# Half-width TensorE tiles, a later weight load, a shorter softplus and a new instruction order in an 8-core Mamba2-plus-FFN kernel

## The chip, the cores and the metric

The kernel runs on all 8 cores of one Trainium2 chip. The cores share no data: each computes two of the 16 sequences. The time is the device time in microseconds of the slowest core, and lower is better. The cores form two dies, 0 to 3 and 4 to 7.

## The reference

A block of a Mamba2 layer and a feed-forward layer with ternary weights, in float32. Cut to what matters:

```python
def mamba2(x):                            # x: (16, 512, 256)
    z, xBC, dt = split(x @ in_proj_w.T)   # 512, 768 and 8 columns
    xBC = silu(causal_conv(xBC, conv_w, taps=4) + conv_b)
    xs, B, C = split(xBC)                 # 512, 128, 128; xs is 8 heads of 64
    dt = softplus(dt + dt_bias)
    S_t = exp(dt * A) * S_{t-1} + (xs * dt) outer B_t    # per head
    y_t = S_t C_t + D * xs
    y = rmsnorm(y * silu(z)) * norm_w
    return y @ out_proj_w.T
h = layernorm(x)
x = x + layernorm(h + mamba2(h))
h = gelu(layernorm(x) @ ternary(W1).T + b1)
x = x + layernorm(layernorm(x) + h @ ternary(W2).T + b2)
```

## The kernel before

A core holds 1024 tokens in 8 tiles of 128 (`t` = 0 to 7, four to a sequence) and in 4 units of two tiles (`n` = 0 to 3). The stages are: the first layer norm and its transpose (`ln1`, `u`, `uT`, with a high part `uT hi` copied by ScalarE and a low part `uT lo` subtracted by VectorE); the input projection for the convolution in 12 groups `q` (`conv in`, six channel groups for each sequence); the four taps of the convolution (`tap0`, `tap1` on ScalarE, `taps` on VectorE, `add tap1` on GpSimd) and `silu`; the gate's projection `z` and `z silu`; the projection for dt (`dt in`, `dt copy`, `dt`) and the softplus chain; then the scan in chunks. Step `conv in` i from 3 on is group i - 3; steps 0 to 2 are the first halves of the first three groups. For each tile the scan has `B and G`, two `diff` matmuls whose exponentials are `decay`, the product `mix` with the masked G, the matmuls `intra` inside a chunk, `inter` and `state` between chunks, then `y`, `gate`, `gateT`, `project`. The last stage, by units, is the feed-forward layer (`u2`, `u2T`, `up`, `gelu`, `hidden hi`, `hidden lo`, `down`) and its layer norms.

Each engine runs its own queue, written out by hand: one table `ORDER` of (step, number) pairs gives the order, and each engine's block takes from it the steps that are its own. Nothing reorders them afterwards; semaphores hold an instruction until its inputs are there and its buffer is free. So a step that waits holds all that is behind it on its engine.

Names and places that the text uses:

- `pC` is three PSUM banks of the convolution, `pY` a fourth, which the fourth group uses and later the output of `intra`. `pZ` holds `z` and later the projection. `pT` is for transposes, `pE` for `dt in`, `diff` and `state`, `pG` for dt, `B and G` and `inter`. A `conv in` step waits until the taps of the last group in its bank are done. A `z` step waits until `z silu` has emptied `pZ`.
- L1377, `intra`: for each of the 8 heads one float32 matmul, 128 rows by 128 stationary columns of `R`, 64 moving columns of `xtok`. A float32 matmul shows in the trace as two pairs of weight load and matmul.
- L768 to L794, the softplus on VectorE, 16 small instructions on 128x64 elements, each waiting for the one before. Instruction 3 needs `softplus exp` on ScalarE (L1097, L1099), which needs instruction 2.
- L1026 is ScalarE's table load. `use(...)` issues one where the step's table is not the one loaded: exponential and logarithm are one table, silu another, gelu a third.
- L1032 and L568, `wdt hi` and `wdt lo`, split the weights of dt. `wdt hi` waits for their load.
- L843 and L845, steps `w1` and `w2`, make the ternary weights on VectorE. L859 and L861, step `b2`, split a bias.
- L579 is `w lo` on GpSimd, the third of which (`w lo` 2) is for the weights of z. L1465, `warm`, is a matmul whose result nobody uses.

Of the kernel before, what the change touches and what calls it, by code (L numbers as in the profile page):

```python
# [8 lines left out]
ALU = mybir.AluOpType  # L9
# [21 lines left out]
SP_STEPS = 16  # L31
# [6 lines left out]
    ("a log", 0), ("wdt hi", 0), ("uT hi", 0), ("tap1", 10), ("w hi", 0), ("uT hi", 1), ("tap1", 11),  # L38
    ("ln1 pow", 0), ("ln1 pow", 1), ("w hi", 1), ("w hi", 2), ("warm", 0), ("x state", 7), ("w lo", 0),
    ("scale state", 7), ("scale state", 0), ("scale state", 3), ("w lo", 1), ("tap0", 0), ("tap1", 0), ("tap0", 1),  # L40
# [3 lines left out]
    ("tap0", 4), ("store", 1), ("tap0", 5), ("ln1 pow", 2), ("add inter", 4), ("softplus exp", 0), ("u", 1),  # L44
    ("uT", 0), ("z silu", 2), ("inter", 0), ("silu", 0), ("silu", 1), ("silu", 2), ("uT lo", 1), ("wdt lo", 0),
    ("silu", 3), ("mask", 0), ("z silu", 3), ("ln1", 2), ("ln1", 3), ("u", 2), ("x state", 3), ("taps", 0),
    ("state", 3), ("uT lo", 2), ("u", 3), ("tap1", 6), ("silu", 4), ("b2", 0), ("uT lo", 3), ("silu", 5),
    ("tap1", 7), ("warm", 4), ("warm", 5), ("warm", 6), ("taps", 1), ("z silu", 4), ("softplus", 0), ("uT", 1),
    ("store", 0), ("conv in", 0), ("store", 2), ("tap0", 6), ("log dt", 0), ("tap0", 7), ("softplus", 1),
    ("softplus", 2), ("taps", 2), ("softplus", 3), ("x token", 0), ("softplus", 4), ("softplus", 5),  # L50
    ("softplus", 6), ("softplus", 7), ("sum exps", 0), ("ln1 pow", 3), ("softplus", 8), ("softplus", 9),
    ("wout scale", 0), ("softplus", 10), ("softplus", 11), ("softplus", 12), ("softplus", 13), ("softplus", 14),
    ("softplus", 15), ("conv in", 1), ("step decay", 0), ("dt floor", 0), ("x token", 1), ("wout lo", 0), ("w1", 0),
    ("taps", 3), ("split sums", 0), ("abs sum", 1), ("state", 7), ("dt decay", 0), ("inter decay", 4),
    ("split sums", 1), ("diff lhs", 0), ("w2", 0), ("mix", 0), ("tap1", 8), ("inter decay", 0), ("conv in", 2),
    ("conv in", 3), ("conv in", 4), ("conv in", 5), ("conv in", 6), ("new state", 0), ("warm", 7), ("taps", 4),
    ("inter decay", 1), ("decay", 0), ("y", 0), ("scale state", 4), ("scale state", 1), ("add tap1", 11), ("z", 0),
    ("mix", 1), ("gate", 0), ("taps", 5), ("new state", 1), ("y", 1), ("gate lo", 0), ("diff lhs", 1),
    ("inter decay", 2), ("uT", 2), ("decay", 1), ("decay", 2), ("scale state", 2), ("add tap1", 0), ("B G copy", 0),
# [59 lines left out]
def build(nc, x, w_dt, w_x, w_z, w_out, w1, w2, cols, rows, b2, out):  # L119
# [30 lines left out]
    with ExitStack() as ctx:  # L150
# [337 lines left out]
        def _(sy):  # L488
            def load(dst, src, done):
                sy.dma_start(dst, src).then_inc(done, 16)  # L490
# [3 lines left out]

            load_x(0)
            load_x(1)
            load(wdt_f[:], w_dt, w_ld["wdt"])
            load(wx_f[:, 0:3], w_x[:, 0:3], w_ld["wx0"])
            load(wx_f[:, 3:6], w_x[:, 3:6], w_ld["wx1"])
            load(wz_f[:], w_z, w_ld["wz"])  # L500
# [1013 lines left out]
```

## Time and profile before

| | us |
|---|---|
| median of three runs | 151.03 (150.67 to 152.75) |
| the profiled execution, device time | 151.22 |
| its span, first to last instruction, slowest core (core 5) | 149.4 |
| spans of the eight cores | 147.2 to 149.4 |
| TensorE busy, share of the span | 129.1, 86% |
| VectorE busy | 117.4, 79% |
| ScalarE busy | 105.4, 71% |
| GpSimd busy | 99.8, 67% |

The profiled execution's own time is 1.8 us over its span, and 0.2 us over the median. An engine's busy share is an average over stages with different limits; windows of time and the chain of work that ended last tell which engine a stage waits for.

### The profile page before, as it was taken

How to read it: one execution, taken by the hardware profiler on the slowest of the kernel's cores; microseconds unless marked ns; L12 is line 12 of the kernel's file. 1: busy time of each engine (PE TensorE's matmuls, PEld its weight loads, DVE VectorE, ACT ScalarE, POOL GpSimd, SP SyncE). 2: the span in 40 equal slices, each digit the busy share in tenths (PEclk: the TensorE clock that was granted, in tenths of full speed). 3: DMA queues.
4: the chain of work that ended last, by engine and by line, in shares of the span. 5: the costliest groups of instructions: out<-in, count | busy, mean ns of one | idle time of the engine just before them, and what ended most of it. 6: DMA issues, size and time to landing. Idle time of an engine off the chain costs nothing.

```text
span 149.4 us, 2739 instructions; the slowest of 8 cores (147.2 to 149.4 us)
## 1 busy us (share of the span) xinstructions
PE 129.1 (86%) x825; PEld 109.1 (73%) x825; DVE 117.4 (79%) x257; ACT 105.4 (71%) x200; POOL 99.8 (67%) x129
## 2 busy tenths in 40 slices
PE   0877999999775899999999999999999999699730
PEld 0646858676564678776897898798999999598720
DVE  0354598898987999999798999999978888455952
ACT  2115999999989689899975555873957965946600
POOL 8216995699069279799999999669655767626010
PEclk9999999999999699999999999999999999999998
DMA  2899930000000000000000000000000020200202
GB/s 54 193 275 328 323 156 22 0 2 0 2 2 0 0 0 4 0 0 0 4 0 0 2 7 0 0 0 0 4 0 0 0 75 2 70 0 7 70 0 70
DMA packets 3554, 6.25 MB, mean 42 GB/s; under 512 B 722, under 2 KB 2772, under 8 KB 3284
## 3 DMA queue, kind: packets, MB, share of 16 engines
q1 hardware_dynamic: 3248, 6.04, 12.7%
q8 instruction: 7, 0.11, 0.3%
q10 hardware_dynamic: 292, 0.04, 0.3%
q14 instruction: 7, 0.06, 0.1%
HBM read 5.03 MB, written 1.05 MB: 41 GB/s over the span
## 4 chain that ended last, share of the span: by engine, by line
PE 51%; ACT 16%; issue 12%; DMA 8%; POOL 4%; DVE 4%; SPq 1%; POOLq 1%; DVEq 0%; ACTq 0%
PE pY L1377 9%; DMA wz_f<-w_z 8%; PE pZ L1403 8%; PE pC L1425 6%; PE pT L1230 5%; PE pC L1454 4%; PE pE L1386 4%; PE pG L1366 4%; ACT L1026 3%; ACT xbc L1081 3%; PE pZ L1302 3%; PE pE L1335 3%; ACT acc L1071 3%; PE pC L1267 2%; ACT xbc L1087 2%
## 5 line engine op out<-in xcount | busy, mean ns | idle before, releaser
L1209 ACT ACTIVATE w_f<-pC,colp 128x256 f32<-128x256 f32 x32 | 13.2, 470 | 8.5 <-PE pC L1425 7.1
L753 DVE SCALAR_TENSOR_TENSOR acc<-pC,colp,acc 128x510 f32<-128x510 f32 (+2 forms) x24 | 16.5, 739 | 0.6 <-ACT acc L1071 0.4
L1425 PE MATMUL pC<-wz_hi,w_t 128*128 128x256 f32 x64 | 16.6, 296 | 0.1
L1377 PEld LDWEIGHTS pY<-xtok,R 128*128 128x128 f32 x128 | 15.2, 192 | 1.6 <-issue 1.2
L1425 PE MATMUL pC<-wz_lo,w_t 128*128 128x256 f32 x64 | 15.8, 282 | 0.0
L1377 PE MATMUL pY<-xtok,R 128*128 128x64 f32 x128 | 15.3, 272 | 0.0
L1026 ACT ACT_TABLE_LOAD x10 | 12.8, 1283 | 2.8 <-issue 2.6
L1454 PE MATMUL pC<-w_t,uTh 128*128 128x256 f32 x56 | 13.4, 280 | 0.0
L1454 PE MATMUL pC<-w_t,uTl 128*128 128x256 f32 x56 | 13.3, 278 | 0.0
L1137 ACT ACTIVATE R<-pE 128x512 f32<-128x512 f32 x16 | 9.6, 598 | 5.0 <-PE pE L1335 4.8
L1425 PEld LDWEIGHTS pC<-wz_hi,w_t 128*128 128x128 f32 x64 | 12.2, 190 | 1.2 <-issue 0.7
L599 POOL TENSOR_TENSOR acc<-acc,xbc 128x511 f32<-128x511 f32 x10 | 12.6, 1283 | 0.0
L1425 PEld LDWEIGHTS pC<-wz_lo,w_t 128*128 128x128 f32 x64 | 12.2, 191 | 0.2 <-issue 0.2
L542 POOL TENSOR_TENSOR rsf<-vef,mhalf 128x2 f32<-128x2 f32 x4 | 3.0, 750 | 13.4 <-DVE vef L719 13.4
L970 DVE TENSOR_TENSOR uTl<-w_f,uTh 128x512 fp32r<-128x512 f32 x10 | 8.3, 833 | 3.6 <-ACT uTh L1218 3.5
L658 POOL TENSOR_TENSOR wx_f<-wx_f 128x512 f32<-128x512 f32 x6 | 9.7, 1611 | 2.1 <-DVE wx_f L869 2.1
L877 DVE SCALAR_TENSOR_TENSOR R<-R,bg 128x1024 f32<-128x1024 f32 x8 | 10.0, 1248 | 1.0 <-ACT R L1137 0.8
L644 POOL TENSOR_TENSOR wx_f<-xtok,rowp 128x512 f32<-128x512 f32 x8 | 9.1, 1139 | 2.5 <-ACT xtok L1148 2.5
L1454 PEld LDWEIGHTS pC<-w_t,uTh 128*128 128x128 f32 x56 | 10.5, 188 | 0.2 <-POOL uTl L684 0.2
L1454 PEld LDWEIGHTS pC<-w_t,uTl 128*128 128x128 f32 x56 | 10.5, 188 | 0.1
L1267 PE MATMUL pC<-uTh,wx_hi 128*128 128x512 f32 (+1 forms) x28 | 10.4, 385 | 0.1
L684 POOL TENSOR_TENSOR uTl<-w_f,uTh 128x512 fp32r<-128x512 f32 x6 | 7.7, 1291 | 3.6 <-ACT uTh L1218 3.6
(196 smaller groups left out, 434.7 us busy)
## 6 DMA issues: line engine op xcount, KB each, us to landing
w_f<-w SPq DMA_DIRECT2D x2, 1024.0 KB, 15.8
X<-x SPq DMA_DIRECT2D x4, 256.0 KB, 10.2
out<-acc SPq DMA_DIRECT2D x8, 128.0 KB, 1.7
wx_f<-w_x SPq DMA_DIRECT2D x2, 384.0 KB, 9.9
wz_f<-w_z SPq DMA_DIRECT2D x1, 512.0 KB, 11.8
wout_f<-w_out SPq DMA_DIRECT2D x1, 512.0 KB, 15.4
b2f<-b ACTq DMA_DIRECT2D x2, 1.0 KB
colp<-cols ACTq DMA_DIRECT2D x1, 26.5 KB, 3.3
```

What stands on the lines that cost most here:

```text
L599: nc.gpsimd.tensor_tensor(acc[q % RING][:, 1:L], acc[q % RING][:, 1:L], xbc[q // CH][:, q % CH, 1:L], ALU.add).then_inc(tap1_added, 1)
L658: nc.gpsimd.tensor_tensor(xd[t % J][:], t1[:], xd[t % J][:], ALU.add).then_inc(yx_ready, 1)
L753: nc.vector.scalar_tensor_tensor(acc[q % RING][:, tap:L], conv_bank(q)[:, 0:L - tap], colp[:, w:w + 1], acc[q % RING][:, tap:L], ALU.mult, ...
L877: nc.vector.scalar_tensor_tensor(Rt, Rt, F32_MAX, bg[t % J][:, 1, :].unsqueeze(1).to_broadcast([P, NH, P]), ALU.min, ALU.mult).then_inc(mi ...
L1026: nc.scalar.preload_act_table_set(table)
L1137: nc.scalar.activation(R[:, t % TB, 4 * k:4 * k + 4, :], pE[:].rearrange("p (h t) -> p h t", h=4), ACT.Exp).then_inc(exp_half, 1)
L1209: nc.scalar.activation(hf[q % 2][:, c, :], pF[q % 2][:, c * HALF:(c + 1) * HALF], ACT.Gelu, bias=colp[:, m:m + 1]).then_inc(gelu_ready, 1)
L1267: nc.tensor.matmul(conv_bank(q)[:, half], wx_hi[:, m, c, :], part[:, c, cols], start=first, stop=False)
L1377: last = nc.tensor.matmul(pY[:, cols], R[:, t % TB, h, :], xtok[t % XTOKS][:, cols], start=True, stop=True)
L1403: last = nc.tensor.matmul(pP[:, j * DM:(j + 1) * DM], part[t % J][:, c, :], w[:, c, :], start=(c, k) == (0, 0), stop=(c, k) == (KI - 1, 2))
L1425: last = nc.tensor.matmul(pF[q % 2][:, c2 * HALF:(c2 + 1) * HALF], w1_t[:, c, m * P:(m + 1) * P], part[n % 2][:, c, :], start=(c, k) == (0 ...
L1454: last = nc.tensor.matmul(f_out(n, j), part[:, c, j * P:(j + 1) * P], w2_t[:, c, :], start=False, stop=(c, j) in last_of_bank and part is hl)
```

## The change

Four edits.

1. `intra` does each head in two halves: two matmuls with 64 stationary columns, whose results go to partitions 0 to 63 and 64 to 127 of the same bank. 16 matmuls of 64x64 stand for 8 of 128x64.
2. The load of `w_dt` moves on the queue from before the convolution's weights to behind those of z.
3. The softplus has 15 VectorE instructions: the first, a copy out of PSUM, now adds the bias as well, and the instruction that added it is gone. The wait for the bias rows moves to the first one, the wait for the last `warm` to the second.
4. A new table `ORDER`.

```diff
             load_x(0)
             load_x(1)
-            load(wdt_f[:], w_dt, w_ld["wdt"])
             load(wx_f[:, 0:3], w_x[:, 0:3], w_ld["wx0"])
             load(wx_f[:, 3:6], w_x[:, 3:6], w_ld["wx1"])
             load(wz_f[:], w_z, w_ld["wz"])
+            load(wdt_f[:], w_dt, w_ld["wdt"])
...
                 if n == 0:
                     dve.wait_ge(dt_ps, B)
+                    dve.wait_ge(w_ld["rows"], 16)
+                    op = nc.vector.tensor_tensor(rc, dt_ps_v[:, :, 0, :],
+                                                 rowp[:, DTB].unsqueeze(1).to_broadcast([P, T, NH]), ALU.add)
+                elif n == 1:
                     dve.wait_ge(warm_ps, WARMS)
-                    op = nc.vector.tensor_copy(rc, dt_ps_v[:, :, 0, :])
-                elif n == 1:
                     op = nc.vector.tensor_tensor(v, dt_ps_v[:, :, 1, :], rc, ALU.add)
                 elif n == 2:
-                    dve.wait_ge(w_ld["rows"], 16)
-                    op = nc.vector.tensor_tensor(v, v, rowp[:, DTB].unsqueeze(1).to_broadcast([P, T, NH]), ALU.add)
-                elif n == 3:
                     dve.wait_ge(sp_exp, 1)
...
-                act.wait_ge(sp_step, 3)
+                act.wait_ge(sp_step, 2)
...
                 for h in range(NH):
                     cols = slice(h * HD, (h + 1) * HD)
-                    last = nc.tensor.matmul(pY[:, cols], R[:, t % TB, h, :], xtok[t % XTOKS][:, cols],
-                                            start=True, stop=True)
+                    for half in (slice(0, P // 2), slice(P // 2, P)):
+                        last = nc.tensor.matmul(pY[half, cols], R[:, t % TB, h, half], xtok[t % XTOKS][:, cols],
+                                                start=True, stop=True)
...
-    ("a log", 0), ("wdt hi", 0), ("uT hi", 0), ("tap1", 10), ("w hi", 0), ("uT hi", 1), ("tap1", 11),
+    ("add tap1", 11), ("warm", 0), ("ln1", 0), ("x state", 7), ("uT hi", 0), ("store", 1), ("warm", 1),
```

What the new order does is shown at three places. Lines of the changed kernel are one lower than before in most functions.

TensorE, behind the third convolution group: before, the fourth group (into `pY`), the last `warm`, the first `z`, a transpose, and then `dt in`.

```order
L1285 MATMUL pY<-uTh,wx_lo 128x512 x2
L1465 MATMUL pE<-tri,ident 128x256
L1302 MATMUL pZ<-wz_hi,uTh 128x512
L1302 MATMUL pZ<-wz_lo,uTh 128x512
L1302 MATMUL pZ<-wz_hi,uTl 128x512
...
L1230 MATMUL pT<-ident,u 128x128 x4
L1248 MATMUL pE<-uTh,wdt 128x512
L1248 MATMUL pE<-uTl,wdt 128x512
```

And in the changed kernel:

```order
L1284 MATMUL pC<-uTh,wx_lo 128x512 x2
L1247 MATMUL pE<-uTh,wdt 128x512
L1247 MATMUL pE<-uTl,wdt 128x512
...
L1266 MATMUL pY<-uTh,wx_hi 128x512
L1266 MATMUL pY<-uTl,wx_hi 128x512
...
L1284 MATMUL pY<-uTh,wx_lo 128x512 x2
L1229 MATMUL pT<-ident,u 128x128 x4
L1255 MATMUL pG<-ident,xtok 128x16 x4
```

`dt in` 0 now stands ahead of the fourth convolution group, its transposes `dt` 0 (L1255) right behind that group, and the first `z` has moved behind the eighth group (`conv in` 10).

ScalarE, from the third group's taps to `softplus exp` (L1097 and L1099 before). `sz` is the output of `z silu`, L1026 a table load.

```order
L1081 ACTIVATE xbc0<-pY,colp 128x511
L1026 ACT_TABLE_LOAD
L1092 ACTIVATE sz<-pZ 128x512
L1060 CAST uTh<-pT 128x2x256
...
L1103 COPY xtok1<-pE 16x512
L1092 ACTIVATE sz<-pZ 128x512
L1071 ACTIVATE acc4<-pC0,colp 128x512
L1071 ACTIVATE acc5<-pC1,colp 128x512
L1026 ACT_TABLE_LOAD
L1097 ACTIVATE pE<-pE 128x64
```

And in the changed kernel:

```order
L1080 ACTIVATE xbc0<-pY,colp 128x511
L1059 CAST uTh<-pT 128x2x256
L1054 ACTIVATE R,absum<-w1_f 128x2048
...
L1102 COPY xtok1<-pE 16x512
L1044 CAST wout_hi<-wout_f 128x1024
L1070 ACTIVATE acc5<-pC1,colp 128x512
L1080 ACTIVATE xbc0<-pC1,colp 128x511
L1096 ACTIVATE pE<-pE 128x64
L1098 ACTIVATE pE<-pE 128x64
L1025 ACT_TABLE_LOAD
```

Two `z silu` and two table loads have left the stretch ahead of `softplus exp`; a table load now follows it.

TensorE, at the first `intra` (L1377), with `inter` 1 (L1366) ahead of it before:

```order
L1302 MATMUL pZ<-wz_hi,uTl 128x512
L1335 MATMUL pE<-drhs,dlhs 128x512
L1366 MATMUL pG<-S,xbc 128x512
L1377 MATMUL pY<-xtok,R 128x64 x8
L1335 MATMUL pE<-drhs,dlhs 128x512
```

And in the changed kernel:

```order
L1301 MATMUL pZ<-wz_hi,uTl 128x512
L1386 MATMUL pE<-wout_f,bg 128x512
L1377 MATMUL pY<-xtok,R 64x64 x16
L1334 MATMUL pE<-drhs,dlhs 128x512
L1365 MATMUL pG<-S,xbc 128x512
L1334 MATMUL pE<-drhs,dlhs 128x512
```

`inter` 1 now stands behind the first `intra`, and the `z` ahead of it is the sixth, where before it was the seventh.

Elsewhere: on GpSimd `w lo` 2 has moved from ahead of the third `ln1 pow` to behind `wout scale`; on VectorE `b2` has moved from between the transposes' low parts into the scan, ahead of `x1` 1; on ScalarE `uT hi` 0 stands first and `wdt hi` behind the first `tap0`; and in the last unit `u2` 3 stands ahead of `gelu` 11, where before it stood behind it.

## Rows read from the trace of the kernel before

**Rows 1.** The page of the slowest core: its span and its chain by line.

```profile
span 149.4 us, 2739 instructions; the slowest of 8 cores (147.2 to 149.4 us)
...
PE pY L1377 9%; DMA wz_f<-w_z 8%; PE pZ L1403 8%; PE pC L1425 6%; PE pT L1230 5%; PE pC L1454 4%; PE pE L1386 4%; PE pG L1366 4%; ACT L1026 3%; ACT xbc L1081 3%; PE pZ L1302 3%; PE pE L1335 3%; ACT acc L1071 3%; PE pC L1267 2%; ACT xbc L1087 2%
```

**Rows 2.** Busy time by windows, core 5: start, end, length, engines, clock, DMA.

```profile
28.50:35.00 6.50, 5.84 (x30) 4.30 (x30) 6.14 (x16) 6.41 (x11) 6.50 (x6) 1.00 0.00 1
41.50:49.50 8.00, 5.11 (x31) 3.94 (x30) 6.53 (x17) 7.22 (x15) 6.19 (x9) 1.00 0.00 1
57.20:108.00 50.80, 50.42 (x354) 43.08 (x353) 48.15 (x91) 38.31 (x78) 44.03 (x46) 1.00 0.00 1
108.00:122.60 14.60, 14.60 (x125) 14.53 (x124) 12.35 (x31) 10.52 (x25) 8.94 (x14) 1.00 0.06 19
```

**Rows 3.** Timeline of TensorE (PE) and its weight loads (PEld), first `intra`.

```profile
57.17 1.89 PE L1377 MATMUL pY<-xtok,R 128*128 128x64 f32 x16
58.93 0.47 PE L1335 MATMUL pE<-drhs,dlhs 128*128 128x512 f32 x1
...
57.17 1.75 PEld L1377 LDWEIGHTS pY<-xtok,R 128*128 128x128 f32 x15 [0.24 <-issue]
```

**Rows 4.** Timeline of TensorE's shortest pieces: `dt` 0 and `abs sums` 0.

```profile
28.18 0.40 PE L1248 MATMUL pE<-uTl,wdt 128*128 128x512 f32 x1
28.51 0.42 PE L1256 MATMUL pG<-ident,xtok 16*128 16x16 f32 x4
...
28.51 0.32 PEld L1256 LDWEIGHTS pG<-ident,xtok 16*128 16x128 f32 x4 [0.37 <-issue]
...
29.59 0.30 PEld L1341 LDWEIGHTS pT<-absum,ones 128*128 128x128 f32 x2
```

**Rows 5.** Timeline of ScalarE, from `wdt hi` to the table load behind `softplus exp`.

```profile
10.32 0.20 ACT L1032 CAST wdt<-wdt_f 128x16 fp32r<-128x16 f32 x1 [4.21 <-DMA wdt_f<-w_dt]
10.43 0.58 ACT L1060 CAST uTh<-pT 128x512 fp32r<-128x512 f32 x1
11.61 0.83 ACT L1041 CAST wx_hi<-wx_f 128x768 fp32r<-128x768 f32 x1 [0.60 <-DMA wx_f<-w_x]
...
20.46 1.28 ACT L1026 ACT_TABLE_LOAD   x1
21.75 0.60 ACT L1092 ACTIVATE sz<-pZ 128x512 f32<-128x512 f32 x1
...
31.02 1.28 ACT L1026 ACT_TABLE_LOAD   x1
32.31 0.21 ACT L1097 ACTIVATE pE<-pE 128x64 f32<-128x64 f32 x1
```

**Rows 6.** Timeline of VectorE, from the third layer norm to the first `mix`.

```profile
17.76 0.88 DVE L719 TENSOR_SCALAR ve<-mv 128x2 f32<-128x2 f32 x1
...
24.61 0.58 DVE L859 CAST b2r<-b2f 1x256 fp32r<-1x256 f32 x2
25.23 0.41 DVE L861 TENSOR_TENSOR b2r<-b2f,b2r 1x256 fp32r<-1x256 f32 x1
...
29.86 0.21 DVE L768 COPY sps<-pG 128x64 f32<-128x64 f32 x1
...
33.35 0.22 DVE L776 TENSOR_SCALAR pE<-pE 128x64 f32<-128x64 f32 x1
...
53.79 1.23 DVE L877 SCALAR_TENSOR_TENSOR R<-R,bg 128x1024 f32<-128x1024 f32 x1 [0.26 <-POOL bg L651]
```

**Rows 7.** Timeline of GpSimd: `w lo` 2.

```profile
16.20 2.41 POOL L579 TENSOR_TENSOR wz_lo<-wz_f,wz_hi 128x1024 fp32r<-128x1024 f32 x1
```

**Rows 8.** Windows from first `B and G` to first `intra`, cores 0 and 5; core 0's timeline.

```profile
49.07:56.34 7.27, 6.38 (x29) 4.20 (x28) 6.94 (x9) 6.57 (x11) 5.68 (x5) 1.00 0.01 2
...
49.76:57.17 7.41, 7.41 (x29) 5.49 (x28) 6.99 (x8) 5.88 (x10) 4.60 (x5) 0.79 0.01 2
...
55.17 0.48 PE L1335 MATMUL pE<-drhs,dlhs 128*128 128x512 f32 x1 [0.89 <-DVE S L918]
```

**Rows 9.** Timeline of ScalarE: `gelu` 10 and 11, then `u2` 3.

```profile
128.24 1.55 ACT L1209 ACTIVATE w_f<-pC,colp 128x256 f32<-128x256 f32 x4
...
130.17 1.11 ACT L1175 ACTIVATE w_f<-w_f,nm,rs 128x256 f32<-128x256 f32 x2
```

More of the change, by code:

```diff
@@ L766, in softplus @@
                     dve.wait_ge(dt_ps, B)
+                    dve.wait_ge(w_ld["rows"], 16)
+                    op = nc.vector.tensor_tensor(rc, dt_ps_v[:, :, 0, :],
+                                                 rowp[:, DTB].unsqueeze(1).to_broadcast([P, T, NH]), ALU.add)
+                elif n == 1:
                     dve.wait_ge(warm_ps, WARMS)
-                    op = nc.vector.tensor_copy(rc, dt_ps_v[:, :, 0, :])
-                elif n == 1:
                     op = nc.vector.tensor_tensor(v, dt_ps_v[:, :, 1, :], rc, ALU.add)
                 elif n == 2:
-                    dve.wait_ge(w_ld["rows"], 16)
-                    op = nc.vector.tensor_tensor(v, v, rowp[:, DTB].unsqueeze(1).to_broadcast([P, T, NH]), ALU.add)
-                elif n == 3:
                     dve.wait_ge(sp_exp, 1)
                     op = nc.vector.tensor_scalar(d, e, 2.0, None, ALU.add)
+                elif n == 3:
+                    op = nc.vector.reciprocal(rc, d)
                 elif n == 4:
-                    op = nc.vector.reciprocal(rc, d)
+                    op = nc.vector.tensor_tensor(z, e, rc, ALU.mult)
                 elif n == 5:
-                    op = nc.vector.tensor_tensor(z, e, rc, ALU.mult)
+                    op = nc.vector.tensor_copy(zs, z)
                 elif n == 6:
-                    op = nc.vector.tensor_copy(zs, z)
+                    op = nc.vector.tensor_tensor(qq, z, zs, ALU.mult)
                 elif n == 7:
-                    op = nc.vector.tensor_tensor(qq, z, zs, ALU.mult)
-                elif n == 8:
                     op = nc.vector.tensor_scalar(p, qq, 1.0 / 11, None, ALU.mult)
-                elif n < 13:
-                    op = nc.vector.scalar_tensor_tensor(p, p, 1.0 / (27 - 2 * n), qq, ALU.add, ALU.mult)
+                elif n < 12:
+                    op = nc.vector.scalar_tensor_tensor(p, p, 1.0 / (25 - 2 * n), qq, ALU.add, ALU.mult)
+                elif n == 12:
+                    op = nc.vector.scalar_tensor_tensor(pp, p, 1.0, z, ALU.add, ALU.mult)
                 elif n == 13:
-                    op = nc.vector.scalar_tensor_tensor(pp, p, 1.0, z, ALU.add, ALU.mult)
-                elif n == 14:
                     op = nc.vector.tensor_scalar(ds, v, 0.0, None, ALU.max)
```

145 lines of the change are left out of this document (70 added, 75 removed), and 11 rows, old and new, of the table ORDER.

## The prediction

> **What bounds the kernel now.** I read three views in this order: the windows, to see which engine each stage keeps busy; the chain of waits, to see whose work it is; and the timelines around what the change touches.
>
> The span falls into four parts. Until about 49 us no engine is full all the time. In 28.5 to 35.0 ScalarE is busy 6.41 of 6.50 us and TensorE 5.84; in 41.5 to 49.5 TensorE has only 5.11 of 8.00 [rows 2]. This part is a dependent sequence that goes through ScalarE and VectorE. From 57.2 to 108 TensorE is busy 50.42 of 50.80 us, and VectorE 48.15 [rows 2]: TensorE bounds, but VectorE has only 2.65 us of idle time in the whole stretch. From 108 to 122.6 TensorE is full. What is left, 27 us, is the dependent end of the last unit. The chain gives `intra` its largest share, 9% of the span [rows 1]: eight groups, all on the path.
>
> So two budgets decide: how much earlier the scan can start, and how much shorter TensorE's work in the scan becomes. VectorE's 2.65 us are a lid on the second.
>
> **Half tiles.** A group starts at 57.17 and the next matmul at 58.93, so it holds TensorE for 1.76 us [rows 3]. The 15 weight loads take 1.75 us with the last one whole (0.19), so one pair of load and matmul follows another every (1.75 - 0.19) / 14 = 0.111 us, and 16 pairs are 1.78. That pace belongs to the weight load: `abs sums`, with one moving column, has two 128-column loads at 0.30 - 0.19 = 0.11 as well [rows 4]. The change makes 32 pairs of half the width. No row shows a half-width pair. The nearest short pair is in `dt` 0, 16 rows by 128 columns: (0.32 - 0.14) / 3 = 0.061 us [rows 4]. The bounds for one pair of the changed kernel, in its share of time, are then 0.111 (the load doesn't get shorter) and half of 0.061 = 0.031 (two halves run side by side at the pace of the short pair). For 32 pairs that is 3.6 and 1.0 us.
>
> I choose between them thus. If the load takes half as long, a pair of the same half takes 0.056. The code issues both passes of one half, then both of the other. Two passes of a half can't overlap each other, but the second pass of one half can overlap the first of the next. Then a head costs two pair times of 0.056 and two steps between halves, which I put at half a pair, 0.028: 0.168 us against 0.223, and 8 heads cost 1.34.
>
> Entering and leaving a different shape costs something. At `dt` 0 the last matmul of `dt in` begins at 28.18 and, like its neighbours of 512 columns, holds the engine some 0.23 us; the next begins at 28.51 [rows 4], 0.10 late, and I take 0.08 more for leaving: 0.18 a group. A group is then 1.52 us, a saving of 0.24, and eight groups save 1.9. The ends are a saving of 8 x (1.76 - 1.0 - 0.18) = 4.6 us and a loss of 8 x (3.6 + 0.18 - 1.76) = 16 us.
>
> The row shows a load of 16 rows and 128 columns that is much faster than one of 128 rows and 128 columns. The Trainium skill (TensorE: Matmul & The Clock Gate, LDWEIGHTS) says that only the number of columns counts, not the rows. The trace disagrees for these two rows, 0.061 against 0.111. By the page's rule the half-width load takes half the time; by the row alone it might not get shorter at all, which is the upper bound above.
>
> The Trainium skill (TensorEngine Tiling (Array Packing), Key Properties) says that different tiles load and compute in parallel, and that a change of tiling mode drains the engine. By the first, 32 pairs cost as 16 at half length, about 0.9 us, a saving near the best end; the second speaks against the change at 16 switches, for which the 0.10 above is the only row.
>
> **The order ahead of the scan.** Here three things add up, seen on VectorE, whose first `mix` begins at 53.79 [rows 6].
>
> - GpSimd's `w lo` 2, 2.41 us [rows 7], runs at 16.20 beside VectorE's third layer norm, where one tiny instruction took 0.88 us [rows 6], and ahead of the third `ln1 pow`. Moved away, `u` 2 and all behind it can start some 0.7 us earlier. What covers it in its new place: the first `z`, which needs it, now comes at about 32 us.
> - The first `z silu` with its table load (1.28 + 0.60), the load ahead of `softplus exp` (1.28) and the second `z silu` (0.5) leave ScalarE's queue ahead of `softplus exp` [rows 5]: 3.6 us. Part of that turns into waiting, since `uT hi` 3 now stands ahead of the fourth group's taps and its transpose is late; I take 1.2 us of idle. `softplus exp` then comes at about 29.5 to 30.5 where it was 32.31. But VectorE can't use all of it: `taps` 2, four wide instructions, stands between, and its last input is `tap1` 5, about when `softplus exp` runs. The softplus goes on at about 31.4 to 32.2 where it was 33.35 [rows 6]: 1.2 to 2.0 us earlier, the 0.7 of the first point within it.
> - One instruction less, 0.26 us from start to start. It stood ahead of `softplus exp`, so it is within the gain just named.
>
> VectorE is busy without a break from there (softplus, `w1`, `taps` 3, `split sums`, `w2`), apart from two short waits, for ScalarE's `tap0` 7 and TensorE's `head sums` 1, which shrink by up to 0.7 together. First `mix` about 1.9 to 2.7 us earlier. In return `b2`, which filled idle time at 24.61, is now in the full stretch: 25.64 - 24.61 = 1.0 us [rows 6]. Net 0.9 to 1.7; I take 1.3.
>
> TensorE must keep up. It has moved six `z` from ahead of 41.5 us to a later place and does one more of them (1.4 us), one `inter` (0.86) and one transpose group (0.44) behind the first `intra` than before. By the queue I get the first `intra` at 52.7 to 53.4 where it was at 57.17 [rows 3]; less the 2.7 us that it owes, TensorE is 1.1 to 1.8 us ahead, as VectorE is.
>
> The clock gives nothing back. On core 5 it fell to half for 3.4 us after TensorE's thin stretch and was 0.79 on average from first `B and G` to first `intra`; core 0 kept 1.00 and needed 7.27 us for what core 5 did in 7.41, because TensorE waits there for VectorE's `S` [rows 8]. So an unbroken 2.4 GHz is worth 0.1 us, and a fall in the same kind of stretch costs as little.
>
> **The load of `w_dt`.** ScalarE waited until 10.32 for it with `uT hi` 0 behind it [rows 5]. Now `uT hi` 0 can run at about 9. What is late next is the load of the convolution's weights: `w hi` 0 had to wait for it until 11.61 in any case [rows 5], so the first `conv in` gains 0.1 to 0.2 us, which `w lo` on GpSimd takes back. A table load of 1.28 now stands behind `uT hi` 0 and is over by about 10.7. Nothing, then, and up to 1.0 us lost if that load collides with the weights. `w_dt` itself, now behind the weights of z, is needed only behind the first `tap0` at 16.
>
> **The end.** `u2` 3 at 130.17 stood behind four gelu instructions, the last two of which are now behind it [rows 9]: 0.7 us on its queue, of which I take 0.3, since its own input, two small GpSimd instructions, is ready hardly earlier.
>
> **The sum.** The scan starts 1.3 us ahead. TensorE saves 1.9 more in it, VectorE can close up by at most 2.65; I let 1.8 through. The end gives 0.3. Together 3.4. From the profiled execution's own 151.2 that gives 147.8 us, or a span of 146.0. The median is 0.2 below that execution, less than my rounding.
>
> **The rivals.**
>
> *The forecast, 0.50:* 146.3 to 149.3.
>
> *Halves fully side by side, 0.17.* For it: nothing in the rows forbids it, and the best end is 4.6 us on TensorE. Against it: VectorE is the lid, 1.3 + 2.65 = 3.95, and the end 0.3, so 151.2 - 4.25 = 147.0, at best 145.3 with TensorE's own stretch behind 108 shortened.
>
> *Halves one after the other, 0.20.* A pair keeps a floor of 0.056 to 0.061, as in `dt` 0 [rows 4]. Then 32 pairs are 1.79 to 1.95, with the switches 1.97 to 2.13: a loss of 0.2 to 0.4 a group, 1.7 to 3.0 in all, against 1.6 from the order. 151.3 to 152.6, say 152.0: no change.
> The Trainium skill (TensorE: Matmul & The Clock Gate, Back-to-back issue gap) names a floor of about 62 ns per matmul in one decode mode, which is what the row's 0.061 looks like.
>
> *Order gives itself back, 0.06.* TensorE idles near 30 and 35 us, and the late `z` push `z silu` and the last `silu` in front of the first `decay`. If ScalarE is 2 us later there, the order's 1.3 are gone and the tiles' part remains: 149.3 to 150.
>
> *Slower, 0.07.* The load's time hangs on the rows, not the columns, and 32 pairs take up to 0.111 each: 151.2 + 16 - 1.6 = 166. It becomes slower by over 2% when the pairs cost more than (1.76 + (3.0 + 1.6) / 8 - 0.18) / 32 = 0.067 us each. Against it: half the columns are half the data; for it: the 16-row load [rows 4].
>
> **How the numbers follow.** A measurement here tells about 2% from no change, 3.0 us. The border is 148.0. Slightly over half of the forecast's range and all of the second case lie below it: 0.28 + 0.17 = 0.45 faster. Slower is the last case, 0.07. The rest, 0.48, is within 2%. The range goes from 145.3, the second case's best, to 152.5, in which I leave out the last case and the edges of the others, some 0.15.
>
> **What would show it.** L1377: pairs in the trace about 0.04 us apart on average and a group of 1.5 us; 1.1 would be the second case, 2.0 or more the third, 2.3 and over the slower one. `softplus exp` near 30 us, first `mix` at 51 to 52, first `intra` near 53. VectorE's idle time between the first `intra` and 108 us under 1.5 us. The number of table loads: 11 against 10. The prediction is wrong if VectorE's idle time stays as it is while TensorE gets faster, since then the scan is bound by latency between the two and not by either.

## The result, and the profile after

The changed kernel took 149.24 us, median of four runs (149.21 to 149.27), the kernel before 150.94 (150.67 to 152.75). The ratio is 0.988, 95% interval 0.985 to 0.992: 1.7 us or 1.1% faster, where 147.8 was forecast. That is the first measurement. On the three chips where the same kernel was timed again, for the experiments, it behaved otherwise: in every one of 23 executions TensorE's granted clock went to 0.81 of full on some or all cores at about 16 us and stayed there, and the time was 157.2 to 157.3, 4% more than the 150.9 or so of the kernel before beside it. So cores are compared one by one from here on, and only those whose clock stayed at full level, or had the one fall that is spoken of. A number behind "clock" is the mean over the core's span.

This is the page of the slowest core after the change, core 1: the span, the chain by engine and by line, and the two groups of `intra` (L1377).

```profile
span 147.4 us, 2995 instructions; the slowest of 8 cores (144.7 to 147.4 us)
...
PE 47%; issue 16%; ACT 16%; DVE 12%; POOL 5%; DVEq 1%; POOLq 1%; ACTq 0%
PE pZ L1403 6%; PE pC L1425 5%; PE pC L1454 5%; PE pT L1229 5%; PE pZ L1301 5%; ACT L1025 4%; PE pY L1377 4%; PE pE L1465 3%; PE pC L1266 3%; PE pE L1334 3%; ACT sz L1091 2%; DVE acc L753 2%; PE pG L1365 2%; DVE ve L719 2%; PE pE L1386 2%
...
L1377 PEld LDWEIGHTS pY<-xtok,R 128*64 128x64 f32 x256 | 8.1, 138 | 4.2 <-DVE R L876 2.3
...
L1377 PE MATMUL pY<-xtok,R 128*64 128x64 f32 x256 | 9.2, 225 | 0.6 <-DVE wz_f L893 0.6
```

`intra` had 9% of the chain and has 4% [rows 1], and its loads now wait 2.3 us for `R`, VectorE's `mix`. The first group, as the timeline of TensorE and its weight loads has it:

```profile
54.34 1.15 PE L1377 MATMUL pY<-xtok,R 128*64 128x64 f32 x32
55.42 0.50 PE L1334 MATMUL pE<-drhs,dlhs 128*128 128x512 f32 x1
...
54.33 1.01 PEld L1377 LDWEIGHTS pY<-xtok,R 128*64 128x64 f32 x32 [0.76 <-DVE R L876]
```

The group is 55.42 - 54.34 = 1.08 us where it was 1.76 [rows 3]. The windows of core 1, with TensorE, loads, VectorE, ScalarE and GpSimd busy and then the clock, answer to [rows 2] and [rows 8]:

```profile
27.50:31.00 3.50, 1.71 (x8) 1.08 (x7) 2.97 (x6) 3.25 (x7) 3.50 (x3) 0.95 0.03 7
31.00:34.00 3.00, 3.00 (x10) 2.43 (x9) 2.62 (x12) 2.26 (x4) 3.00 (x3) 0.50 0.00 0
...
54.30:106.00 51.70, 49.77 (x493) 38.39 (x493) 49.52 (x91) 40.89 (x83) 42.44 (x47) 1.00 0.01 2
106.00:120.00 14.00, 14.00 (x124) 13.67 (x121) 12.21 (x33) 10.39 (x24) 10.04 (x13) 1.00 0.05 19
```

Two things are to be seen. In the scan TensorE, which had 0.4 us of idle time, has 1.9, and VectorE still has 2.2. And for three microseconds at 31 the clock is at half, 1.2 GHz. What it cost is in the list of the cores, with the span and mean clock of each:

```profile
core 0: 145.4 us, clock 0.988
core 1: 147.4 us, clock 0.974
core 2: 145.3 us, clock 0.984
core 3: 145.6 us, clock 0.986
core 4: 144.7 us, clock 0.985
core 5: 147.4 us, clock 0.974
core 6: 147.3 us, clock 0.974
core 7: 144.9 us, clock 0.985
```

Cores 1, 5 and 6 have the fall and need some 2 us more than the others. Not all of that is the fall's. Their first `conv in` also comes later, at 12.70 us, where the others have 11.55 to 12.26. From it to the first `mix` they take 39.74 us and the others 38.17 to 38.19, so the fall costs 1.6; from `mix` on all need 94.9 to 95.4. TensorE's timeline on core 1 shows what it did before the fall:

```profile
26.24 0.42 PE L1255 MATMUL pG<-ident,xtok 16*128 16x16 f32 x4 [0.67 <-ACT xtok L1102]
...
30.04 0.47 PE L1266 MATMUL pC<-uTh,wx_hi 128*128 128x512 f32 x1 [1.79 <-DVE acc L753]
30.35 0.40 PE L1266 MATMUL pC<-uTl,wx_hi 128*128 128x512 f32 x1
30.58 0.58 PE L1266 MATMUL pC<-uTh,wx_hi 128*128 128x512 f32 x1
30.96 0.63 PE L1266 MATMUL pC<-uTl,wx_hi 128*128 128x512 f32 x1
```

It idled 0.67 us ahead of `dt` 1 and 1.79 ahead of `conv in` 10. Then a product of 512 columns went from 0.40 to 0.63. Core 0 made the same two pauses, 0.67 and 1.78, and kept its clock:

```profile
29.61 0.47 PE L1266 MATMUL pC<-uTh,wx_hi 128*128 128x512 f32 x1 [1.78 <-DVE acc L753]
```

So such pauses don't bring the fall by themselves. ScalarE and VectorE on core 1, against [rows 5] and [rows 6]:

```profile
28.29 0.20 ACT L1096 ACTIVATE pE<-pE 128x64 f32<-128x64 f32 x1
...
34.90 0.60 ACT L1091 ACTIVATE sz<-pZ 128x512 f32<-128x512 f32 x1 [1.63 <-PE pZ L1301]
```

```profile
43.82 0.29 DVE L819 CAST xtok<-pG 128x128 fp32r<-128x128 f32 x1 [2.31 <-PE pG L1322]
...
52.44 1.31 DVE L876 SCALAR_TENSOR_TENSOR R<-R,bg 128x1024 f32<-128x1024 f32 x1
```

`softplus exp` is 4.0 us earlier (28.29 against 32.31), but `z silu` waits 1.63 us for `z`, which the slow products delay, and VectorE waits 2.31 for `head sums` 0 (0.73 on core 0). Of the 4.0 us only 1.35 are left at the first `mix` (52.44 against 53.79). On core 0, whose clock stayed up, the first `mix` comes at 50.43.

### The profile page after: what moved, and what is told of

It reads as the page before. It is cut to its first block, busy times and chain, and to the rows that moved or that the text cites. A ratio compares the mean times of both kernels' runs of the same rounds, so it can differ in the third digit from the quotient of the medians.

```text
span 147.4 us, 2995 instructions; the slowest of 8 cores (144.7 to 147.4 us)
## 1 busy us (share of the span) xinstructions
PE 127.6 (87%) x953; PEld 103.4 (70%) x953; DVE 117.7 (80%) x256; ACT 106.5 (72%) x201; POOL 97.2 (66%) x129
## 4 chain that ended last, share of the span: by engine, by line
PE 47%; issue 16%; ACT 16%; DVE 12%; POOL 5%; DVEq 1%; POOLq 1%; ACTq 0%
PE pZ L1403 6%; PE pC L1425 5%; PE pC L1454 5%; PE pT L1229 5%; PE pZ L1301 5%; ACT L1025 4%; PE pY L1377 4%; PE pE L1465 3%; PE pC L1266 3%; PE pE L1334 3%; ACT sz L1091 2%; DVE acc L753 2%; PE pG L1365 2%; DVE ve L719 2%; PE pE L1386 2%
## 5 line engine op out<-in xcount | busy, mean ns | idle before, releaser
L1454 PE MATMUL pC<-w_t,uTh 128*128 128x256 f32 x56 | 14.3, 291 | 0.3 <-DVE uTl L969 0.3
L542 POOL TENSOR_TENSOR rs<-ve,mhalf 128x2 f32<-128x2 f32 x8 | 6.9, 867 | 7.4 <-DVE ve L719 7.2
L1377 PEld LDWEIGHTS pY<-xtok,R 128*64 128x64 f32 x256 | 8.1, 138 | 4.2 <-DVE R L876 2.3
L623 POOL TENSOR_TENSOR drhs<-c_rhs,colp 64x512 fp32r<-64x512 f32 x8 | 9.9, 1246 | 1.6 <-DVE c_lhs L824 1.0
L876 DVE SCALAR_TENSOR_TENSOR R<-R,bg 128x1024 f32<-128x1024 f32 x8 | 10.9, 1362 | 0.0
L1465 PE MATMUL pE<-tri,ident 128*128 128x256 f32 x16 | 6.6, 572 | 4.2 <-POOL tri L536 4.2
L1377 PE MATMUL pY<-xtok,R 128*64 128x64 f32 x256 | 9.2, 225 | 0.6 <-DVE wz_f L893 0.6
```

What stands on the lines that cost most here:

```text
L542: nc.gpsimd.tensor_tensor(rs[:, J * n:J * n + J], ve[:, J * n:J * n + J], mhalf[:], ALU.pow).then_inc(done, 1)
L623: nc.gpsimd.tensor_tensor(drhs[0:HALF_ROWS, heads], c_rhs[:, g].bitcast(F32).unsqueeze(1).to_broadcast([HALF_ROWS, NH // 2, P]), hsel.unsq ...
L876: nc.vector.scalar_tensor_tensor(Rt, Rt, F32_MAX, bg[t % J][:, 1, :].unsqueeze(1).to_broadcast([P, NH, P]), ALU.min, ALU.mult).then_inc(mi ...
L1377: last = nc.tensor.matmul(pY[half, cols], R[:, t % TB, h, half], xtok[t % XTOKS][:, cols], start=True, stop=True)
L1454: last = nc.tensor.matmul(f_out(n, j), part[:, c, j * P:(j + 1) * P], w2_t[:, c, :], start=False, stop=(c, j) in last_of_bank and part is hl)
L1465: nc.tensor.matmul(pE[:, 0:2 * P], ident[:], tri[:].rearrange("p a t -> p (a t)"), start=True, stop=True).then_inc(warm_ps, 1)
```

## The experiments

Twelve runs in four groups; each group ran on one chip of its own, with the kernel before beside it.

**1. Group one: the unaltered kernel, and the parts by themselves.**

> The changed kernel unaltered, as the yardstick of this call: 149.2 us, a ratio of 0.988 to the kernel before. Where a core's clock falls at about 30 us its first mix comes 38.7 to 39.8 us after its first conv in, elsewhere 38.2.

Measured: 157.19 us (156.96 to 157.59, six runs; before, 150.93), with the clock of most cores at 0.81 from 16 us on. The expected time is missed by 8 us. The low clock stood in 36 of 48 core executions. Ten of the twelve others span 144.4 to 145.8, as in the first measurement; one with the single fall has 147.4, one 148.3.

Whole tiles again, in the new order:

```diff
-                    for half in (slice(0, P // 2), slice(P // 2, P)):
-                        last = nc.tensor.matmul(pY[half, cols], R[:, t % TB, h, half], xtok[t % XTOKS][:, cols],
-                                                start=True, stop=True)
+                    last = nc.tensor.matmul(pY[:, cols], R[:, t % TB, h, :], xtok[t % XTOKS][:, cols],
+                                            start=True, stop=True)
```

> The changed kernel with intra in one matmul per head, as before. An intra group goes from 1.08 back to 1.76 us, 8 groups are 5.4 us of TensorE. Theory 1 (VectorE is the lid, TensorE runs behind it in the scan): most of that is not seen in the time, 0.5 to 2.5 us slower than the changed kernel. Theory 2 (TensorE sets the scan, as the chain of waits said): 4 to 5.4 us slower, near 154.

Half tiles in the kernel before, that edit the other way round, in the old order:

> The kernel before with half tiles alone. Theory 1 (VectorE's 2.65 us of idle time is the lid): 1 to 2.7 us faster than before, 148.3 to 150. Theory 2 (TensorE sets the scan): 4 to 5.4 us faster, 146. If the clock falls more often with shorter groups, no gain.

Measured: whole tiles in the new order 162.6 us, again with the low clock in each run; half tiles in the old order 150.25 (ratio 0.995, 0.993 to 0.997). The two traces have cores at full clock. First `mix` on VectorE, core 0 of the new order with whole tiles and then core 7 of the old order with halves:

```profile
49.58 1.31 DVE L876 SCALAR_TENSOR_TENSOR R<-R,bg 128x1024 f32<-128x1024 f32 x1
```

```profile
53.67 1.23 DVE L877 SCALAR_TENSOR_TENSOR R<-R,bg 128x1024 f32<-128x1024 f32 x1 [0.26 <-POOL bg L651]
```

and the scan of each, from the first `intra` on, again whole tiles first:

```profile
50.95:106.40 55.45, 54.33 (x370) 45.30 (x369) 50.62 (x93) 42.20 (x86) 43.40 (x47) 1.00 0.01 1
```

```profile
56.90:106.30 49.40, 46.74 (x480) 36.58 (x479) 48.37 (x87) 36.42 (x76) 43.28 (x46) 1.00 0.01 2
```

With the first `conv in` of each core (12.56 and 12.26 on core 0 before and after, 11.46 and 13.01 on these two) the kernels can be laid side by side, each on one core with a full clock:

| kernel | first `conv in` to first `mix` | first `mix` to the end of the span |
|---|---|---|
| before (core 0) | 40.6 | 95.4 |
| old order, half tiles (core 7) | 40.7 | 95.0 |
| new order, whole tiles (core 0) | 38.1 | 97.6 |
| changed kernel (core 0) | 38.2 | 95.0 |

That separates the parts. The order is worth 2.5 us ahead of the scan and costs 2.2 us in it as long as the tiles are whole: TensorE then works 54.33 of 55.45 us. Half tiles are worth 0.4 us in the old order and 2.6 in the new one, though they save TensorE up to 8 x 0.68 = 5.4 us in both. One core for each kernel is thin, so here are the others of the same traces. In the new order they agree: 97.6 on the second core with whole tiles, 95.0 to 95.4 on the four others with halves. In the old order the one core chosen has the second longest way of its eight. The second column is 95.4 to 95.9 before (median 95.63) and 94.3 to 95.3 with halves (94.65), and the whole execution gained 0.7 us. So half tiles are worth 0.4 to 1.0 us there. In the old order VectorE is the limit at once (48.37 of 49.40). Neither part is worth much without the other. Theory 2 falls both times, and theory 1's ranges are missed by a little: 2.6 on the cores where 0.5 to 2.5 was expected, 0.7 in the time where it was 1 to 2.7.

**2. TensorE kept busy in its two pauses.** Four products whose output nobody reads, one ahead of `dt` 1 and three ahead of `conv in` 10:

```diff
+            def keep(_):
+                nc.tensor.matmul(pZ[:, 0:2 * P], ident[:], tri[:].rearrange("p a t -> p (a t)"), start=True, stop=True)
+
-            run({"warm": warm,
+            run({"keep": keep, "warm": warm,
...
-    ("split sums", 0), ("dt", 1),
+    ("split sums", 0), ("keep", 0), ("dt", 1),
...
-    ("conv in", 10),
+    ("keep", 3), ("keep", 2), ("keep", 1), ("conv in", 10),
```

> The changed kernel with four matmuls that nobody needs (0.43 us each, into the bank of z before its first use), one ahead of dt 1 and three ahead of conv in 10, where TensorE idles for 0.67 and 1.79 us. Theory A (the fall of the clock at 30 us on some cores costs the slowest core about 2 us): the clock stays up on all cores, spans of all cores near 145, time 1.5 to 2.2 us under the changed kernel, 147.3. Theory B (a fall there costs nothing, as the prediction had it; the three late cores are late for another reason): clock up and the time unchanged.

Measured: 157.6 us, since in each of the five executions four or all eight cores stood at 0.81; in this one it is die 0. Of the cores at full clock three had nothing else:

```profile
core 4: 148.9 us, clock 0.984
core 5: 145.1 us, clock 0.987
core 6: 144.4 us, clock 0.985
core 7: 145.8 us, clock 0.990
```

Core 4 fell at 14.3 us, ahead of the filled place and behind 4.5 us of idle TensorE. The windows of core 6, here first with the products and then in the changed kernel:

```profile
24.50:30.00 5.50, 4.77 (x23) 3.60 (x23) 4.91 (x11) 5.24 (x9) 4.78 (x4) 1.00 0.01 1
30.00:34.00 4.00, 3.22 (x16) 2.36 (x15) 3.55 (x18) 3.94 (x8) 3.24 (x3) 1.00 0.00 2
```

```profile
24.50:30.00 5.50, 3.07 (x14) 1.93 (x15) 4.99 (x10) 5.37 (x9) 3.92 (x3) 1.00 0.00 1
30.00:34.00 4.00, 3.98 (x12) 3.23 (x13) 3.59 (x14) 3.04 (x6) 4.00 (x4) 0.57 0.01 4
```

TensorE busy 4.77 us instead of 3.07, no fall follows, and from the first `conv in` to the first `mix` the core needs 38.05 us instead of 39.74. Its first `conv in` is 1.2 us earlier, so core 7 is the better match: it starts at 12.70 as the three fallen cores do, keeps its clock and needs 38.17. (Core 3 of the changed kernel in group four starts at 12.69 and keeps its clock without the products.) Such pairs of cores are weak evidence, so I counted all runs. Cores with a mean clock of 0.973 to 0.976, the mark of this one fall, are 19 of 140 full-clock core executions in the variants without these products (this order, half tiles), and none of 30 in the two variants with them in groups one and two. If the products did nothing and the cores fell independently, none of 30 would come about once in 80 times. But 7 of the 19 come from the first measurement; in groups one and two, on the same chips as the products, the share without them is 2 of 26, and at that share none of 30 comes about once in 11 times.

A third variant has the products too, the last one of group four. There a delay on VectorE made a new and longer pause of TensorE, 2.64 us ahead of `dt in` 0. In its trace the clock of core 3 went to half at 26.0 us, in that pause, and stayed there until 32.8; core 2 had the same pause and kept its clock:

```profile
26.70 0.80 PE L1246 MATMUL pE<-uTh,wdt 128*128 128x512 f32 x1 [2.64 <-DVE uTl L735]
```

So the fall comes behind pauses of TensorE, on some cores and not on others, and that it stays away where they are filled is probable and not shown. The gain was not seen in a whole execution either, because each run of these variants had the low clock on other cores. What the fall costs an execution is seen in group three.

**3. Group two, another chip: `head sums` earlier, alone and with the products.**

> The changed kernel, unaltered, timed again as the yardstick of this group. From its first measurement: a core whose clock stays at full level between the first transposes and the last products spans 144.5 to 145.9 us, a core whose clock falls once at about 30.5 spans 147.3 to 147.5, and the execution takes 1.8 us more than its slowest core: 149.2 if one core of eight falls, 147.7 if none does. Kernel before: 150.9, its cores 147 to 149.

```diff
-    ("conv in", 11), ("z", 3), ("head sums", 0),
+    ("conv in", 11), ("head sums", 0), ("z", 3),
```

> The changed kernel with head sums 0 ahead of z 3 in TensorE's order, nothing else. Theory: VectorE no longer waits 2.3 us (on a core whose clock fell; 0.7 on the others) for head sums 0 behind z 3, which itself waits for ScalarE's z silu 2; mix 0 and the end come 0.7 to 1.0 earlier on undisturbed cores (144.2 instead of 145.2) and up to 2.0 earlier on a core whose clock fell (145.5 instead of 147.4), so 147.3 to 148.3 in all. Rival (VectorE's wait only moves, to the second head sums or to the decay factors of mix 0): 149.0 to 149.3.

> The changed kernel with two edits: four products of 128 columns by 256 that write nothing used are put where TensorE idles (one ahead of dt 1, three ahead of conv in 10), and head sums 0 goes ahead of z 3 in TensorE's order. Theory (the single fall of the clock comes from TensorE's idle 0.7 and 1.8 us at 25.6 to 30.0): no core falls at 30.5, the slowest core is then one of the undisturbed 145.9 or less, and the time 147.7 or less instead of 149.2. VectorE's two waits of 0.7 us for the head sums shrink to one or none, worth up to 1.0 more where mix 0 follows (146.7). Rival (the fall is drawn by chance, whatever TensorE does): a core still falls in most executions and the time stays within 0.3 of the yardstick.

Measured: unaltered 157.20, with `head sums` earlier 156.97 (ratios to the kernel before 1.041 and 1.041), with both edits 157.29, each time with the low clock on some or all cores. Seven cores at full clock with `head sums` earlier had a median span of 145.5, against 145.2 in the changed kernel's first runs: nothing gained. VectorE on core 6 of the variant with both edits:

```profile
40.40 0.28 DVE L818 CAST xtok<-pG 128x128 fp32r<-128x128 f32 x1
...
43.71 0.29 DVE L818 CAST xtok<-pG 128x128 fp32r<-128x128 f32 x1 [1.28 <-PE pG L1321]
```

The changed kernel waited 0.73 us for the first and 0.71 for the second `head sums` on such a core; now it is nothing and 1.28. The wait moved, as the rival said, and at most 0.3 us remained at the first `mix` (from the first `conv in` 38.03 and 37.87 us on the two undisturbed cores, 38.05 to 38.17 with the products alone).

**4. The same halves in another order.**

```diff
-                for h in range(NH):
-                    cols = slice(h * HD, (h + 1) * HD)
-                    for half in (slice(0, P // 2), slice(P // 2, P)):
+                for half in (slice(0, P // 2), slice(P // 2, P)):
+                    for h in range(NH):
+                        cols = slice(h * HD, (h + 1) * HD)
```

> The changed kernel with the same half tiles issued in another order: first all sixteen heads of the first half of the target rows, then all sixteen of the second, so that no two neighbours write different halves. Theory (the halves run side by side because they lie in different halves of TensorE's columns and stand next to each other): a group of 32 products takes 1.8 us or more instead of 1.08, the eight groups 5.8 us more of TensorE, and a core spans 149 or more. Rival (a product of half the columns is simply half as long): the group stays at 1.1 and the cores at 145 to 147.

One execution, 163.76 us, with four cores at 0.81; the other four span 149.0 to 152.4. Core 4, full clock, span 149.0:

```profile
51.61 1.90 PE L1377 MATMUL pY<-xtok,R 128*64 128x64 f32 x32
53.44 0.50 PE L1334 MATMUL pE<-drhs,dlhs 128*128 128x512 f32 x1
```

The group takes 53.44 - 51.61 = 1.83 us, more than whole tiles (1.76). Less the 0.10 for entering, a pair costs (1.83 - 0.10) / 32 = 0.054 us by itself; with neighbours in different halves it is (1.08 - 0.10) / 32 = 0.031. The timeline shows how: in the changed kernel the matmuls of a group begin two at a time, and with 32 loads in 1.01 us, the last one whole (0.14), one two follows another every (1.01 - 0.14) / 15 = 0.058 us; here they begin one at a time. The theory's numbers hold (1.8 or more, 149 or more), the rival falls. By the Trainium skill (TensorEngine Tiling (Array Packing), Key Properties) different tiles load and compute in parallel; these two groups, 1.08 and 1.83 us, agree with that.

**5. Group three, a third chip: does the place of `w_dt` draw the clock down?**

```diff
             load_x(1)
+            load(wdt_f[:], w_dt, w_ld["wdt"])
...
             load(wz_f[:], w_z, w_ld["wz"])
-            load(wdt_f[:], w_dt, w_ld["wdt"])
```

> The changed kernel with one edit undone: the load of w_dt stands again ahead of the loads of w_x, as in the kernel before; the order of all other work is the changed one. In the two groups of runs so far the changed kernel's clock stood at 0.81 from about 16 us on in 78 of 96 core executions (157.2 us), the kernel before's in 10 of 208 (150.9). Theory A (w_x arriving earlier lets the front of the kernel run without its pause, and the clock answers that): with w_dt ahead again TensorE and VectorE pause at 10 to 12 us, the clock stays at full level in most cores, and the time is near 149 to 150. Theory B (the new order of the instructions behind 12 us does it): the clock stands at 0.81 as before, 157 or a little more. On cores with a full clock the span is 0.3 to 1.0 above the 145.2 of the changed kernel, since the first products come later.

The same two lines exchanged in the kernel before, with `wdt hi` moved behind `w lo` 0:

> The kernel before with one part of the change: the load of w_dt goes behind that of w_z, and ScalarE's conversion of it (wdt hi) goes behind w lo 0, since it would else wait there with all its queue. Whole tiles, the old order and sixteen softplus steps stay. Theory A (the earlier arrival of w_x draws the clock down): most executions stand at 0.81 from about 16 us on, near 163. Theory B (the new order does it): 0.81 stays as rare as before, and the time is 149.5 to 151.0, the 0.3 to 1.0 that the loads give minus what VectorE's taps lose of it.

Measured: with the load in front 156.8 (147.49 to 157.11), the low clock in 16 of 56 core executions. In the kernel before with the load late a mean clock of 0.81 to 0.90 in 16 of 112, and in the kernel before itself 0.82 to 0.87 in 14 of 136; runs without it took 151.0 and 150.9, ratio 1.001 (1.000 to 1.003). So the later load alone neither gains time nor draws the clock down.

Two of the seven executions with the load in front had no core at 0.81. One had no fall either and took 147.49; its longest core is core 5, 145.7 us at a clock of 0.988. In the other three cores span 147.4, two of them with the mark of the single fall (0.974), and it took 149.24. Same kernel, same chip: where the fall comes on some cores, the execution is 1.75 us longer.

**6. Group four, a fourth chip: the load in front against the changed kernel beside it, with the products and `b2` moved.**

> The changed kernel, unaltered, beside the next one on the same chip. Theory A' (the place of the load of w_dt decides how often the clock stands at 0.81 from 16 us on): here most core executions stand at 0.81 (in the groups before, 78 of 96), and far fewer in the next kernel (16 of 56 with the load in front, on another chip). Rival (the chip or its moment decides, not the load): both kernels of this group show it equally often. Cores with a full clock span 144.5 to 145.9, or 147.4 with one fall at 30.5.

```diff
-    ("inter decay", 6), ("b2", 0), ("gateT", 0),
+    ("inter decay", 6), ("gateT", 0),
...
-    ("uT lo", 3),
+    ("b2", 0), ("uT lo", 3),
```

> The changed kernel with three edits: the load of w_dt ahead of w_x again, the four products that fill TensorE's two pauses at 25.6 and 28.3 us, and b2's preparation moved out of the scan to VectorE's pause of 1.4 us at 22.2 us, ahead of uT lo 3. Theory (behind the first mix VectorE alone sets the pace, so that 1.0 us of its work taken out there comes off the end): cores with a full clock span 143.5 to 144.9 instead of 144.5 to 145.9, no core falls at 30.5, and an execution without any disturbed core takes 146.5 to 146.8. Rival (TensorE's copy of the bound takes over as soon as VectorE loses 1.0): 144.9 to 145.5 on those cores, 147.3 in all. Share of executions at 0.81: see the kernel beside it.

Measured: 157.3 and 160.0 us. The low clock stood in 46 of 88 core executions of the changed kernel and in 42 of 64 of the variant with the load in front: theory A' falls. On full-clock cores the variant spans 146.5 to 149.8, median 147.8, 2 us longer than the kernel that it should have beaten (145.6). VectorE and GpSimd on core 2 say why:

```profile
21.25 3.59 DVE L857 CAST b2r<-b2f 1x256 fp32r<-1x256 f32 x2
24.87 0.41 DVE L859 TENSOR_TENSOR b2r<-b2f,b2r 1x256 fp32r<-1x256 f32 x1
```

```profile
21.04 2.38 POOL L578 TENSOR_TENSOR wz_lo<-wz_f,wz_hi 128x1024 fp32r<-128x1024 f32 x1
23.38 1.31 POOL L598 TENSOR_TENSOR acc<-acc,xbc 128x511 f32<-128x511 f32 x1
```

Two copies of 256 elements, 0.58 us in the kernel before [rows 6], took 3.59, 2.32 and 1.24 from start to end: the first ended when `w lo` 2 ended, the second when the next GpSimd instruction did, each within 0.2 us. The Trainium skill (Trainium Architecture — The Big Picture, What this means for kernel authors) calls the port pair that VectorE and GpSimd share an exclusive lock; that fits both ends here.

What this variant does tell is the scan. Its first `mix` on core 2 comes at 52.54 and the span is 147.3: 94.8 us. The changed kernel beside it has 145.6 - 50.78 = 94.8 too. One microsecond of VectorE's work less in the scan gives nothing. In the two traces VectorE is 0.93 us ahead behind the place where `b2` was; then `S` runs beside a GpSimd instruction and takes 1.50 us instead of 0.88, and the rest goes into a later wait:

```profile
98.08 1.50 DVE L905 TENSOR_TENSOR S<-S,etot 128x512 f32<-128x512 f32 x1
```

```profile
97.25 0.88 DVE L906 TENSOR_TENSOR S<-S,etot 128x512 f32<-128x512 f32 x1
```

**How often the clock was low, by order.** All kernels with the new order (and with it the shorter softplus) together: 326 of 512 core executions in the four groups, in every group more than beside it (36 of 48, 42 of 48 and 46 of 88 for the changed kernel itself, 16 of 56 with the load in front). All with the old order: 56 of 632. In its first measurement the changed kernel had none of 32. Half tiles alone (4 of 72) and the later load alone (16 of 112) stay with the old order's share; the new order with whole tiles (42 of 64) has the high one. So the order of the instructions raises the chance, and chips differ in how far. (The shorter softplus, which no run has alone, begins some 10 us behind the drop.) Which of its moves does it, and by what, no run tells. The rows ahead of the drop don't set executions apart: from 9 to 16 us core 0 of the changed kernel has TensorE busy 5.52 us in its first measurement, where the clock stayed, and 5.52 in group two, where it went to 0.81:

```profile
9.00:16.00 7.00, 5.52 (x38) 4.63 (x36) 4.59 (x10) 6.06 (x10) 4.33 (x4) 1.00 0.97 321
```

```profile
9.00:16.00 7.00, 5.52 (x39) 4.62 (x37) 4.48 (x10) 5.89 (x10) 4.28 (x4) 1.00 0.96 302
16.60:151.00 134.40, 127.82 (x904) 106.38 (x902) 108.94 (x231) 99.05 (x191) 86.93 (x105) 0.81 0.05 15
```

## Why the prediction came out as it did

The time lies in the range and 1.4 us above the forecast. Point by point:

- **Half tiles, 1.52 us a group: mis-sized.** The group is 1.08, the saving 0.68 and not 0.24. That two passes of one half don't overlap held: 0.054 us apart in experiment 4, where 0.056 was put. What failed is the two steps of 0.028 between halves: a head was to take 0.168 us and takes (1.08 - 0.10) / 8 = 0.12, two pair times and nothing between them. The second rival, halves fully side by side, is what happens. Entering and leaving were put at 0.18; the group with halves apart leaves about 0.10 for both.
- **The order ahead of the scan, first `mix` 1.9 to 2.7 us earlier: right** where the clock stays up (2.5 from the first `conv in`, 2.8 on core 0). Between the slowest cores, 5 before and 1 after, of which the second has the fall, it is 1.35.
- **`b2` in the scan, minus 1.0: wrong.** Taking it out again gave back nothing there (94.8 us from the first `mix` to the end, with it and without). It lies in slack that the scan has anyway.
- **VectorE closes up by 1.8 of its 2.65 us: wrong.** It closed up by 0.5. Idle time went from 2.65 to 2.2 on VectorE and from 0.4 to 1.9 on TensorE. This is the condition that the prediction named for being wrong: the scan is now set by what the engines hand to each other (`mix` to `intra`, `S` to the next products, GpSimd between), not by the sum of one engine's work. TensorE's 5.4 us first paid for the 2.2 that the order had put into the scan; beyond that they bought 0.4 on cores 0, 0.7 by the medians of eight cores. Which of the waits would have to go for more, no run shows.
- **"The clock gives nothing back": wrong.** The fall costs 1.6 us on a core and 1.75 in an execution (149.24 against 147.49), a little more than the 1.4 us between forecast and result. The statement was taken from a fall at 50 us, where TensorE waited for VectorE anyway and 7.41 us stood against 7.27 [rows 8]. The new order made two pauses at 25.6 and 28.3 us, and where a fall comes behind them it meets products that ScalarE's `z silu` waits for. One core of eight is enough, since the slowest counts.
- **The load of `w_dt`, nothing:** right, 1.001 alone.
- **Table loads, 11 against 10:** right. `gelu` and `u2` at the end moved with everything else: `u2` 3 from 130.17 to 127.39 us on core 1, 2.8 earlier, of which 1.35 had been there since the first `mix`; the span ended 2.0 earlier, so 0.8 was given back at the end, where I had counted on 0.3 more.

On cores whose clock stays at full level the change is worth 148.5 - 145.2 = 3.3 us (medians of 98 core executions before in group one and 25 after in the first measurement), next to the 3.4 of the sum. That is luck and not a confirmation: the terms for `b2` and for the scan missed in opposite directions, 1.0 too low and some 1.4 to 1.7 too high. The first `conv in`, put at nothing, came no earlier: 10.66 to 12.63 us on the eight cores before, 11.55 to 12.70 after, so that the 0.3 between the two cores 0 of the table is spread.

What stays open: the low clock's cause within the new order, whether filled pauses really keep the single fall away, and whether the kernel with the two pauses filled reaches the 147.5 us that one undisturbed execution showed. No variant was found that beats both kernels on every chip. On the four chips of the experiments the old order with half tiles, 150.25 us on one of them, was the fastest that I ran by its median.

## What to carry to other kernels

When one engine's work in a stage shrinks, ask what it hands over and when, before taking the next engine's idle time as gain: here 5.4 us of TensorE bought 0.4 to 1.0 in one order and 2.6 in another. A fall of the clock has no fixed price; it costs what the products behind it hold up (0.1 us ahead of the first `intra` before, 1.6 at 31 us after), so read the pauses of TensorE that an order makes ahead of a place where others wait for it. And time an all-core kernel on more than one chip before a gain of 1% is believed.

## What the hardware showed that I had not expected

- A third level of the granted clock, 0.81, between the two of [rows 8]: in the traces kept it sets in at 15.8 to 17.5 us, 11.6 to 13.3 us after TensorE's first instruction (4.2 us), and holds to the end of the work. It costs 7 to 10 us with half tiles and 12 to 13 with whole ones. In groups three and four some cores of the old order had means of 0.86 to 0.90 instead; no trace of one was kept. The Trainium skill (TensorE: Matmul & The Clock Gate, Seeing it yourself) describes a peak-current limiter at 13/16 of the clock that takes a whole die. The level, 0.81, agrees with the traces; but here it took pairs of cores, as 2 and 3 at 0.83 beside 0 and 1 at 0.99 on the same die:

```profile
core 0: 147.2 us, clock 0.988
core 1: 148.5 us, clock 0.994
core 2: 160.4 us, clock 0.827
core 3: 160.2 us, clock 0.826
```

- Pairs of load and product with 64 columns take 0.054 us each in one half of the array and 0.031 on average when neighbours lie in different halves, against 0.111 for 128 columns. The loads got shorter with the columns; the upper bound of the prediction, that they would not, was far off.
- A copy of 256 elements on one partition took 0.27 us or 2.32 us on VectorE, depending on what GpSimd ran at the time.
